# Rows of one-hot sources one chunk sooner, and the first pass's one-hots against an iota in PSUM

### What is the reference?

```python
# pass 0: a 16x16 matrix for each edge, made from its attributes
h = relu(edge_attr @ W1 + b1); weights = (h @ W2 + b2).reshape(-1, 16, 16)
out = segment_sum(einsum('ei,eio->eo', x[src], weights), dst) + x @ root
# passes 1 and 2: out = segment_sum(xw[src] * norm[:, None], dst) + b
# pass 3: relation matrices (230 types), messages mapped by tanh, weighted
msg_tan = einsum('ei,eio->eo', h_tan[src], rel_weight[etype]) + rel_emb[etype]
msg = exp_map_zero(msg_tan, c)
# pass 4: relation matrices (90 types), scaled by an edge term
msg = einsum('ei,eio->eo', h[src], W_rel[rel_type]) * e
# after each layer
x = layernorm(x + layer(x))
```

### What was edited?

In passes 1 to 4 `spread_rows` of chunk k-1 is issued behind the load of chunk k, where it was that of chunk k-2. The waits inside it, and the number of row buffers, stay as they are. In pass 0 the iota that the two one-hot comparisons read is a float32 copy in bank 7 of PSUM, written once by VectorE, where it was a bf16 tile in SBUF.

```diff
-        iota_q = sb("iota_q", [P, P], BF16)
...
+        iota_ps = PS[:, 7, P:2 * P]
...
                 for s in range(S):
                     load(l, 0, s)
-                    if l and s >= 2:
-                        spread_rows(l, 0, s - 2)
+                    if l and s:
+                        spread_rows(l, 0, s - 1)
                     if s >= LAG:
                         store(l, 0, s - LAG)
...
                     for s in range(S):
                         load(l, it, s)
                         if l:
-                            if s >= 2:
-                                spread_rows(l, it, s - 2)
+                            if s:
+                                spread_rows(l, it, s - 1)
                             else:
-                                spread_rows(l, it - 1, s + S - 2)
+                                spread_rows(l, it - 1, S - 1)
...
                 if l:
-                    for s in (S - 2, S - 1):
-                        spread_rows(l, IT - 1, s)
+                    spread_rows(l, IT - 1, S - 1)
...
-            pool.tensor_copy(identh[:, :], ident[:, :])
-            pool.tensor_copy(iota_q[:, :], iota_f[:, :]).then_inc(ev["pool_consts"], 1)
+            pool.tensor_copy(identh[:, :], ident[:, :]).then_inc(ev["pool_consts"], 1)
...
             dve.tensor_tensor(BASE[Q, :], PSF[0:NQ, 0:NF], X[Q, :], ALU.add).then_inc(ev["root_used"], 1)
+            dve.tensor_copy(iota_ps, iota_f[:, :])
...
                             dve.wait_ge(hist_done, it * S + (s + 1))
-                            dve.tensor_tensor(ohq[:, :, :], bc_r(iota_q[:, 0:NQ], CH), bc_c(dq[:, k], NQ), ALU.is_equal)
-                            dve.tensor_tensor(ohr[:, :, :], bc_r(iota_q[:, 0:NJ], CH), bc_c(dr[:, k], NJ),
+                            dve.tensor_tensor(ohq[:, :, :], bc_r(iota_ps[:, 0:NQ], CH), bc_c(dq[:, k], NQ), ALU.is_equal)
+                            dve.tensor_tensor(ohr[:, :, :], bc_r(iota_ps[:, 0:NJ], CH), bc_c(dr[:, k], NJ),
                                               ALU.is_equal).then_inc(ohr_built, 1)
```

### What did one profiled run look like?

One profiled execution on the slowest core, in us unless ns is written; L12 is line 12 of the kernel. 1 busy time (PEld: TensorE's weight loads), 2 busy tenths in 40 slices (PEclk: granted clock), 3 DMA queues, 4 the chain that ended last, 5 costly groups with the idle time before them and its releaser, 6 DMA issues.

```text
span 27957.8 us, 173433 instructions
## 1 busy us (share of the span) xinstructions
PE 13241.9 (47%) x54473; PEld 10742.0 (38%) x54473; DVE 10316.0 (37%) x11022; ACT 6735.9 (24%) x5442; POOL 13169.2 (47%) x13642
## 2 busy tenths in 40 slices
PE   3444444443887775887884333333333222222222
PEld 2333333332666664666663333333333222222222
DVE  4444444444222221222222333333333344444444
ACT  0111111111444442444442222222222211111111
POOL 4454544444444444444444444444444355555554
PEclk7777777776777876777776666666666655555555
DMA  1000000000111111111111000000000111111111
GB/s 23 15 17 16 17 16 16 17 16 18 32 33 32 33 33 24 33 32 33 32 33 23 23 22 22 23 23 22 22 23 22 25 30 34 34 34 34 35 34 30
DMA packets 820176, 725.19 MB, mean 26 GB/s; under 512 B 440044, under 2 KB 738620, under 8 KB 819370
## 3 DMA queue, kind: packets, MB, share of 16 engines
q1 hardware_dynamic: 384006, 583.04, 6.2%
q0 software_dynamic: 436000, 140.61, 4.6%
HBM read 556.23 MB, written 166.38 MB: 26 GB/s over the span
## 4 chain that ended last, share of the span: by engine, by line
another core or an unknown queue 35%; PE 18%; issue 15%; DVE 15%; DVEq 12%; ACTq 2%; DMA 1%; ACT 1%; POOL 1%; SPq 0%; POOLq 0%
PE PS L724 8%; DVE big L1132 7%; DVEq L1137 5%; PE PS L685 4%; DVEq L926 3%; PE PS L726 2%; PE PS L783 2%; DVEq L1107 1%; DVE acc L1103 1%; DVE shared L1183 1%; PE PS L668 1%; DMA wide<-edge_types 1%; DVEq L1284 1%; DVEq L1104 1%
## 5 line engine op out<-in xcount | busy, mean ns | idle before, releaser
L569 POOL DMA_INDIRECT deep<-table,idx x13125 | 12687.6, 967 | 14153.6 <-issue 3852.5
L1132 DVE TENSOR_TENSOR big<-PS,deep 128x768 f32<-128x768 f32 (+4 forms) x2750 | 2985.7, 1086 | 10616.0 <-remote 7107.6
L724 PE MATMUL PS<-tparts,hot 125*128 125x400 f32 x20000 | 5285.5, 415 | 1703.6 <-DVE deep L1281 1423.2
L724 PEld LDWEIGHTS PS<-tparts,hot 125*128 125x128 f32 x20000 | 4273.3, 228 | 2338.1 <-DVE deep L1281 1507.7
L783 PE MATMUL PS<-wx,hot 115*128 115x272 f32 x12500 | 2318.5, 361 | 4717.5 <-ACT hot L901 2926.0
L783 PEld LDWEIGHTS PS<-wx,hot 115*128 115x128 f32 x12500 | 2214.9, 258 | 4821.0 <-issue 3470.3
L685 PE MATMUL PS<-w0b_sb,big 128*128 128x256 f32 x6250 | 2009.5, 475 | 3145.3 <-issue 1668.8
L783 PE MATMUL PS<-w,hot 90*128 90x256 f32 x6250 | 1513.1, 428 | 4102.8 <-DVE big L1132 2551.9
L1281 DVE TENSOR_REDUCE deep<-PS 128x64 f32<-128x1600 f32 x750 | 1148.6, 1545 | 5881.1 <-remote 2648.9
L783 PEld LDWEIGHTS PS<-w,hot 90*128 90x128 f32 x6250 | 1370.6, 326 | 4245.2 <-DVE big L1132 2776.3
L892 ACT ACTIVATE deep<-wide,negrel 128x3200 bf16<-128x3200 bf16 x375 | 1096.8, 2956 | 7581.5 <-DMA wide<-edge_types 7366.6
(11 more groups left out here) (268 smaller groups left out, 5938.6 us busy)
## 6 DMA issues: line engine op xcount, KB each, us to landing
deep<-table,idx POOLq DMA_INDIRECT x13125
wide<-edge_types SPq DMA_DIRECT2D x250, 800.0 KB
wide<-pick_codes SPq DMA_DIRECT2D x250, 640.0 KB
running<-msg SPq DMA_DIRECT2D x250, 212.5 KB
running<-msg SPq DMA_DIRECT2D x250, 200.0 KB
running<-msg SPq DMA_DIRECT2D x125, 400.0 KB
wide<-in_edge_attr SPq DMA_DIRECT2D x125, 200.0 KB
idx<-in_src SPq DMA_DIRECT2D x625, 12.5 KB
```

Source lines behind the costliest of these rows:

```text
L569: pool.indirect_dma_start(g[:, j, 0:GW[l]], None, tab_dram[l][:, :], bass.IndirectOffsetOnAxis(ap=idx[:, s, j:j + 1], axis=0)).then_inc(ga ...
L724: pe.matmul(o, poneh[0:NQ, m, c], tparts[0:NQ, k, m * JC:m * JC + JC], start=m == 0 and k == 0, stop=False)
L1132: dve.tensor_tensor(products(j), matv(l, j, n), xs, ALU.mult).then_inc(mats_free, 1)
```

### How long did it take before?

| | |
|---|---|
| time, median of 3 runs | 27939.52 us (27921.05 to 27952.15) |
| the profiled execution's own time | 27959.56 us |
| span of its profile | 27957.8 us |
| granted TensorE clock, mean | 0.66 |
| busy: PE, DVE, ACT, POOL | 13241.9, 10316.0, 6735.9, 13169.2 us |

### What did the forecast say?

GpSimd's gather bursts, about 1.25 us per gather, and what follows their end were taken to set the pace. Gains of 230 + 540 + 80 = 850 us gave 27,090 us, between 26,500 and 27,750.

### Faster or slower?

Faster: a run takes 4.2% less time than it did.

The changed kernel took 26746.95 us (median of 8 runs, 26697.69 to 26799.89) against 27930.29 us (27904.69 to 27952.15, 8 runs): a ratio of 0.9577, interval 0.9566 to 0.9587. Of the profiled executions the span fell from 27957.8 to 26807.5 us, by 1150 us. Each pass ends with 100 gathers of the nodes' rows, whose first start marks the end of the pass.

| pass | before | after | difference |
|---|---|---|---|
| 0 | 6740.6 | 6061.5 | -679.1 |
| 1 | 4090.3 | 4062.0 | -28.3 |
| 2 | 4091.2 | 4110.4 | +19.2 |
| 3 | 7232.2 | 6812.1 | -420.1 |
| 4 | 5644.7 | 5602.6 | -42.1 |

A forecast was written before the change was run, and what follows sets the result against it.

The forecast's parts named there:

- The prediction of 850 us: Whole kernel: 230 us from the first pass, 540 from the fourth and 80 from the fifth; faster by over 0.2% given 0.85.
- GpSimd loses no gather time once the comparisons read the iota from PSUM.: First pass: PSUM-reading products slow no gather, so 87 ns on each of 3,125 gathers, 272 us in all, is recovered.
- The comparisons keep their length, unless a four-byte operand in PSUM makes them twice as long.: First pass: the two one-hot comparisons stay at 3.40 and 2.8 us; doubled, they would cost 125 x 6.2 us = 775 us.
- the way to a slower kernel that the prediction named: Nothing passes a burst's end and PSUM comparisons double: 775 us more, less 272 us, 28,440 us; slower given 0.06.
- 230 us of the first pass.: First pass: most of GpSimd's 272 us lies on the path, since Vector resumes only after a burst ends: 230 us.
- Rows sooner let TensorE start 11 us earlier, of which 540 us are kept.: Fourth pass: at most 1,400 us over 125 chunks; Vector's in-burst stalls leave 1.4 products, 4.3 us a chunk, 540 us.
- VectorE resumes only after a burst ends.: First and fourth passes: Vector stalls inside a gather burst; its third product started at 18071.93, when the burst had just ended.
- 80 us of the fifth pass; nothing of the second and third.: Fifth: TensorE rarely waits for Scalar, may give 80 us; second and third: TensorE waits for Vector, nothing.

### Why was the prediction right, and which terms were off?

The change made the kernel 4.2% faster (ratio 0.9577, 0.9566 to 0.9587), 1150 us of the profiled span: 679 us in the first pass over the edges, from the iota in PSUM, and 420 us in the fourth, from rows asked for sooner. With each part alone the kernel had ratios of 0.9821 (rows) and 0.9767 (iota), which add up to that of both within their intervals. The prediction of 850 us held as a whole partly by luck: its term for the first pass was too small by 449 us, while those for the fourth and fifth were too large by 158 us. What it did not foresee is that, while GpSimd issues gathers without a break, the signals that TensorE gives to VectorE and ScalarE come many microseconds late, so that both gains depend on where the gathers pause.

- *GpSimd loses no gather time once the comparisons read the iota from PSUM.* Right: the mean gather of the first pass fell from 1031 to 950 ns, and bursts got 264 us shorter, against 272 us foretold. It is the second input in SBUF that holds GpSimd up and not its type: with the same iota in float32 but in SBUF the gathers stayed at 1031 ns and the kernel at ratio 1.0005. The Trainium skill says of this, in "SBUF — State Buffer", section "Who interferes with whom", that a `tensor_tensor` with both inputs in SBUF contends with GpSimd's reads; the runs agree, and show it for a gather, up to 4.0 us in the lines shown where it takes 0.94. The same section of the Trainium skill infers that a `tensor_tensor` leaves GpSimd's descriptor generation alone; for these gathers, which are DMAs issued by GpSimd, the measurement says otherwise.
- *The comparisons keep their length, unless a four-byte operand in PSUM makes them twice as long.* They kept it: 3.41 and 2.75 us. So the way to a slower kernel that the prediction named did not open.
- *230 us of the first pass.* Right in sign, too small by three: it was 679 us. The step that was off took the pattern of bursts as given. Before, 62 bursts of mostly 50 gathers ran for 67 us each; after, 120 bursts, nearly all of 25, because the first 25 gathers of a pair now ended before the load for the next ones had landed, in the chunk looked at by 4 us. GpSimd's idle time fell by 419 us on top of the 264. Over the pass the delays of signals from TensorE to ScalarE fell from 2884 to 1902 us, and those to VectorE rose from 871 to 1345 us, together 508 us less. That a break alone can shorten the pass was shown with no change to the iota: a pause of about 7 us behind each 25 gathers gave GpSimd more to do and made the first pass 1372 us shorter (6740.6 to 5368.4; ratio 0.9525 overall). That the 419 us are due to the breaks is argued from the traces and this run; no run had the iota in PSUM and kept the bursts double. With pause and PSUM iota together the pass took 5657.9 us, 290 us more than with the pause alone, so that what the iota gains beyond the gather time is not its own: it depends on where breaks fall.
- *Rows sooner let TensorE start 11 us earlier, of which 540 us are kept.* The mechanism was right, the size 420 us. Averaged over the chunks, the first product came 12.9 us sooner after the last one of the chunk before. But TensorE and VectorE now hand over inside the burst, and the stretch from the first to the seventh product grew by 9.4 us, which leaves 3.4 us a chunk, where 4.3 us were forecast. Of the 9.4 us, 7.9 are delays of TensorE's signals, whose sum in bursts grew from 2037 to 3022 us over the pass: 5.5 us each on average, against 0.14 us outside bursts.
- *VectorE resumes only after a burst ends.* Too strict, and it is not the burst's data that it waits for. In the changed kernel the third product started at 17040.55, some 5 us before the burst ended. With a pause of about 7 us after the 12th of 25 gathers, the fourth pass of the changed kernel fell from 6812.1 to 5356.3 us (ratio 0.9031 to the kernel before), and the delays from 3022 to 1580 us.
- *80 us of the fifth pass; nothing of the second and third.* 42 us in the fifth, which the scatter of single executions (about 50 us) hardly lets one tell from nothing. The second and third changed by -28 and +19 us, within it.

What stays open is by which path gathers hold up what TensorE gives, or whether it is its matmuls that end late, and whether a gather stretched by a comparison serves as a break; the latter would explain why the iota in PSUM cost time beside the pause.

### What carries over to other kernels?

Where GpSimd issues many gathers in a row, look at the waits of VectorE and ScalarE for TensorE; if a wait is put down to "remote" and its giver had long finished, a short pause between or within bursts is worth a try: pauses in the first pass took the kernel before to a ratio of 0.9525, pauses in the fourth took the changed kernel from 0.9577 to 0.9031. The fifth pass, where such delays add up to 2798 us, was not tried. Work made ready sooner is worth only what the burst lets through. For VectorE work beside gathers, one input in PSUM spared GpSimd here, but the gain has to be measured again whenever the pattern of bursts changes. A balance of gains and delays should be made over all chunks of a pass: in the fourth pass one chunk showed an earlier start of 11.5 us, the average was 12.9 us.

### What did the runs show of the hardware?

- A signal from TensorE to VectorE took 0.15 us on average outside bursts of gathers and 5.1 us inside those of the fourth pass, nearly all up to 17 us before and up to 22 us after the change. In the first pass before the change a signal from TensorE to ScalarE took 0.05 us in the first 10 us of a burst and 21.3 us on average between 10 and 20 us.
- A signal from ScalarE or VectorE to TensorE took at most 0.14 us in the same bursts.
- SyncE's queue is slowed as well: its small register instructions took 0.037 us (median) outside bursts and 0.70 us more than 5 us into one, so that three loads that are issued in 1.35 us otherwise took 5.0 us before and 6.3 us after (medians, pass 0).
- 6 to 7 us of memsets after 12 or 25 gathers made the kernel faster by more than 4% each, with GpSimd the busier for it: 13841.7 us in place of 13169.2 with the pauses in the first pass.
- A gather issued under a VectorE comparison with both inputs in SBUF took up to 4.16 us with the bf16 iota and up to 4.18 us with the float32 one; with the iota in PSUM it took 0.94 to 0.96 us.
